# The orthogonal matrices of the scan attention: their iteration moved from a stage of its own into the two sorted expert stages of layer two

### What is the reference?

```python
    # layer two, experts (called twice, before and after the layer's attention)
    for e in range(E):
        he = jax.nn.gelu(flat @ w1[e].T + b1[e], approximate=False)
        oe = he @ w2[e].T + b2[e]
        out = jnp.where((assign == e)[:, None], oe, out)
    ...
    # layer three, attention
    def polar_orth(W):
        u, s, vt = jnp.linalg.svd(W.astype(jnp.float32), full_matrices=False)
        return u @ vt
    ...
        P1 = polar_orth(Wp1).astype(x.dtype)
        P2 = polar_orth(Wp2).astype(x.dtype)
        def combine(left, right):
            z = left @ P1.T + right @ P2.T
            return rms(z)
        h = jax.lax.associative_scan(combine, seq, axis=1)
```

### What does the change do?

The polar stage is gone. Its 24 turns are run in two halves of 12 inside the two `L1` sorted stages (`POLAR`: 12 turns with the first coefficients; then 4 with the first and 8 with the second), on TensorE behind the ranking matmuls and ahead of the first block's turn, on VectorE behind the block table and ahead of the first weight copies. The first half loads the matrices and does the scaling, and stores its state to a new DRAM tensor `PX`; the second loads `PX` and stores `PT`. The load of the matrices, or of the state, stands on SyncE's list ahead of the row groups. GpSimd's power stands ahead of its wait for the slots. The PSUM tiles `psH` and `psO` of the blocks hold the iteration's products. `stage_L1_ffn` becomes `stage_L1_ffn_first` and `stage_L1_ffn_second`, which differ in the new argument `part`. The removed lines are those of `polar` and its call; the others are these:

```diff
-def polar(nc, name, W, PT):
...
+POLAR = [[(0, 12)], [(0, 4), (1, 8)]]
...
-def sorted_moe(nc, name, W, kind, X, S, full):
+def sorted_moe(nc, name, W, kind, X, S, full, part=None):
...
+            pw0 = st.sb("pw0", [128, 2, 2, 128])
+            px = st.sb("px", [128, 2, 2, 128])
+            pa = st.sb("pa", [128, 2, 128])
+            pb = st.sb("pb", [128, 2, 128])
+            pc = st.sb("pc", [128, 2, 128])
+            aI = st.sb("aI", [128, 2, 128])
+            psq = st.sb("psq", [128, 128])
+            prows = st.sb("prows", [128, 2])
+            ptot = st.sb("ptot", [128, 2])
+            pinv = st.sb("pinv", [128, 2])
...
+        if not normed_here:
...
+            RUNS = POLAR[part]
+            POLAR_STEPS = sum(count for _, count in RUNS)
...
                     sp.dma_start(gb[:, 1], W["L1_ln2_b"].to_broadcast([128, D])).then_inc(const_in, 16)
+                    if part == 0:
+                        sp.dma_start(pw0[:], W["P_w"].rearrange("(m t) p c -> p m t c", t=2)).then_inc(polar_in, 16)
+                    else:
+                        sp.dma_start(px[:], S["PX"].rearrange("p (m t c) -> p m t c", m=2, t=2)).then_inc(polar_in, 16)
                     tiles = S["H"].rearrange("(t g p) c -> g p t c", t=GT, p=128)
...
                                  ).then_inc(xs_in[n], 16)
+                if not normed_here:
+                    sp.wait_ge(polar_x, 2 * (1 + POLAR_STEPS))
+                    if part == 0:
+                        sp.dma_start(S["PX"].rearrange("p (m t c) -> p m t c", m=2, t=2), px[:]).then_inc(polar_out, 16)
+                        sp.wait_ge(polar_out, 16)
+                    else:
+                        for m in range(2):
+                            sp.dma_start(S["PT"][m], px[:, m, 1]).then_inc(polar_out, 16)
+                        sp.wait_ge(polar_out, 32)
...
                         pool.tensor_tensor(rstd[:, r], vare[:, r], half[:, r], ALU.pow).then_inc(rstd_done, 1)
+                if part == 0:
+                    pool.wait_ge(total_copied, 1)
+                    pool.tensor_tensor(pinv[:], ptot[:], half[:, 0:2], ALU.pow).then_inc(inv_done, 1)
                 pool.wait_ge(slots_done, 1)
...
                 pe.matmul(psR[:, 256:512], ones[:], flat, start=True, stop=True).then_inc(ranked, 1)
+                if part == 0:
+                    pe.wait_ge(rows_summed, 1)
+                    pe.matmul(psL[:, 0:2], ones[:], prows[:], start=True, stop=True).then_inc(total_ready, 1)
+
+                def gram(n, m):
+
+                    pe.wait_ge(polar_x, n + 1 + m)
+                    pe.matmul(psH[m][:, 0:128], px[:, m, 0], px[:, m, 0], start=True, stop=True).then_inc(gram_ready, 1)
+
+                def square(n, m):
+                    pe.wait_ge(gram_copied, n + 1 + m)
+                    pe.matmul(psH[m][:, 128:256], pa[:, m], pa[:, m], start=True, stop=True).then_inc(square_ready, 1)
+
+                def apply(n, m):
+                    pe.wait_ge(poly_ready, n + 1 + m)
+                    pe.matmul(psO[m][:, 0:128], px[:, m, 1], pb[:, m], start=True, stop=True)
+                    pe.matmul(psO[m][:, 128:256], pb[:, m], px[:, m, 1], start=True, stop=True).then_inc(step_ready, 1)
+
+                if not normed_here:
+                    first = 0
+                    for _, turns in RUNS:
+                        with pe.Fori(first, first + turns) as i:
+                            for f in (gram, square, apply):
+                                for m in range(2):
+                                    f(i * 2, m)
+                        first += turns
+                    pe.wait_ge(polar_x, 2 * (1 + POLAR_STEPS))
...
                         a.copy(yT[:, q % 2], psX[q % 2][:]).then_inc(turned_taken, 1)
+
+                if part == 0:
+                    a.wait_ge(total_ready, 1)
+                    a.copy(ptot[:], psL[:, 0:2]).then_inc(total_copied, 1)
...
                     link(v.tensor_copy(rows[:, :, D:SROW], bc(pack[:, TID:TID + AT], SROW - D)))
+                    if part == 0:
+                        v.wait_ge(polar_in, 16)
+                        for m in range(2):
+                            link(v.tensor_tensor(psq[:], pw0[:, m, 0], pw0[:, m, 0], ALU.mult))
+                            link(v.tensor_reduce(prows[:, m:m + 1], psq[:], AX.X, ALU.add))
+                        v.sem_inc(rows_summed, 1)
                 v.wait_ge(ranked, 1)
...
                 v.tensor_scalar(which[:], eb[0:1], 7.0, None, ALU.min).then_inc(which_done, 1)
+
+                if not normed_here:
+                    if part == 0:
+                        v.wait_ge(inv_done, 1)
+                        for m in range(2):
+                            v.tensor_scalar(px[:, m], pw0[:, m], pinv[:, m:m + 1], None, ALU.mult).then_inc(polar_x, 1)
+                    else:
+                        v.wait_ge(polar_in, 16)
+                        v.sem_inc(polar_x, 2)
+                    for ph, (ca, _, _) in enumerate((QUINTIC, CUBIC)):
+                        v.tensor_scalar(aI[:, ph], ident[:], ca, None, ALU.mult).then_inc(scaled, 1)
+                    v.wait_ge(scaled, 2)
+                    first = 0
+                    for ph, turns in RUNS:
+                        _, cb, cc = (QUINTIC, CUBIC)[ph]
+                        with v.Fori(first, first + turns) as i:
+                            n = i * 2
+                            for m in range(2):
+                                v.wait_ge(gram_ready, n + 1 + m)
+                                v.tensor_copy(pa[:, m], psH[m][:, 0:128]).then_inc(gram_copied, 1)
+                            for m in range(2):
+                                v.wait_ge(gram_copied, n + 1 + m)
+                                v.scalar_tensor_tensor(out=pc[:, m], in0=pa[:, m], scalar=cb, in1=aI[:, ph], op0=ALU.mult,
+                                                       op1=ALU.add).then_inc(scaled, 1)
+                            for m in range(2):
+                                v.wait_ge(square_ready, n + 1 + m)
+                                v.wait_ge(scaled, n + 3 + m)
+                                v.scalar_tensor_tensor(out=pb[:, m], in0=psH[m][:, 128:256], scalar=cc, in1=pc[:, m], op0=ALU.mult,
+                                                       op1=ALU.add).then_inc(poly_ready, 1)
+                            for m in range(2):
+                                v.wait_ge(step_ready, n + 1 + m)
+                                v.tensor_copy(px[:, m].rearrange("p t c -> p (t c)"), psO[m][:, 0:256]).then_inc(polar_x, 1)
+                        first += turns
...
-def stage_L1_ffn(nc, W, X, S):
+def stage_L1_ffn_first(nc, W, X, S):
     positions(nc, "a1", W, X, S)
-    sorted_moe(nc, "m1", W, "L1", X, S, S["Xfull"])
+    sorted_moe(nc, "m1", W, "L1", X, S, S["Xfull"], 0)
+
+
+def stage_L1_ffn_second(nc, W, X, S):
+    positions(nc, "a1", W, X, S)
+    sorted_moe(nc, "m1", W, "L1", X, S, S["Xfull"], 1)
...
 def stage_L2_attn(nc, W, X, S):
-    polar(nc, "po", W, S["PT"])
     prep(nc, "p6", W, X, S["XNT"])
...
-STAGES = [stage_L0_ffn, stage_L0_attn, stage_L0_ffn, stage_L1_ffn, stage_L1_attn, stage_L1_ffn,
+STAGES = [stage_L0_ffn, stage_L0_attn, stage_L0_ffn, stage_L1_ffn_first, stage_L1_attn, stage_L1_ffn_second,
           stage_L2_ffn, stage_L2_attn, stage_L2_ffn, stage_L3_ffn, stage_L3_attn, stage_L3_ffn]
...
+        "PX": nc.dram_tensor("PX", [128, 512], F32).ap(),
```

More of the change, by code:

```diff
@@ L3863, in sorted_moe @@
         y_done = st.sem("y_done")
+        if not normed_here:
+            polar_in = st.sem("polar_in")
+            rows_summed = st.sem("rows_summed")
+            total_ready = st.sem("total_ready")
+            total_copied = st.sem("total_copied")
+            inv_done = st.sem("inv_done")
+            polar_x = st.sem("polar_x")
+            gram_ready = st.sem("gram_ready")
+            gram_copied = st.sem("gram_copied")
+            square_ready = st.sem("square_ready")
+            scaled = st.sem("scaled")
+            poly_ready = st.sem("poly_ready")
+            step_ready = st.sem("step_ready")
+            polar_out = st.sem("polar_out")
+            RUNS = POLAR[part]
+            POLAR_STEPS = sum(count for _, count in RUNS)
         NCN = 4 if normed_here else 6
```

107 lines of the change are left out of this document (removed).

### What did one profiled run look like?

One profiled execution on the slowest core, in us unless ns is written; L12 is line 12 of the kernel. 1 busy time (PEld: TensorE's weight loads), 2 busy tenths in 40 slices (PEclk: granted clock), 3 DMA queues, 4 the chain that ended last, 5 costly groups with the idle time before them and its releaser, 6 DMA issues. The chain is left out here.

```text
span 5256.8 us, 79067 instructions
## 1 busy us (share of the span) xinstructions
PE 3657.2 (70%) x27066; PEld 2286.8 (44%) x27066; DVE 2491.2 (47%) x6270; ACT 1679.8 (32%) x3293; POOL 1787.7 (34%) x2262
## 2 busy tenths in 40 slices
PE   6918999999793846499995864365545471888655
PEld 4804666666591634134342553264235350222234
DVE  4423544555452644354542553335344722777671
ACT  1702434444271212254442211040104110565411
POOL 4851222220384435333321434550016151121114
PEclk9956977999896975699997885577657655999855
DMA  4536877887342022222312003331023242111124
GB/s 146 77 85 195 260 212 212 240 255 227 124 84 38 8 70 42 61 60 58 75 36 62 5 25 81 91 52 43 14 98 55 84 110 82 53 58 61 62 80 93
DMA packets 475895, 496.06 MB, mean 94 GB/s; under 512 B 46070, under 2 KB 435900, under 8 KB 473244
## 3 DMA queue, kind: packets, MB, share of 16 engines
q1 hardware_dynamic: 389244, 417.77, 27.1%
q0 software_dynamic: 82816, 67.11, 8.2%
q10 hardware_dynamic: 3456, 6.29, 0.3%
HBM read 289.58 MB, written 226.64 MB: 98 GB/s over the span
## 5 line engine op out<-in xcount | busy, mean ns | idle before, releaser
L3711 DVE CUSTOM_DVE_ANT_0 a_t<-a_psR,a_pos 128x512 f32<-128x512 f32 x512 | 332.2, 686 | 196.4 <-DMA a_pos<-PR 68.0
L3604 ACT ACTIVATE a_pT<-a_psR 128x1024 f32<-128x1024 f32 x256 | 262.1, 1024 | 475.0 <-PE a_psR L3518 475.0
L1704 DVE TENSOR_REDUCE a_mx<-a_psR 128x2 f32<-128x1024 f32 x256 | 300.9, 1219 | 98.2 <-PE a_psR L1543 87.6
L1635 ACT ACTIVATE a_pT<-a_psR 128x1024 f32<-128x1024 f32 x256 | 260.9, 1024 | 218.3 <-PE a_psR L1561 214.9
L3512 PE MATMUL a_psR<-a_ident,a_t 128*128 128x128 f32 x2048 | 316.0, 304 | 8.6 <-ACT a_pT L3604 7.2
L3512 PEld LDWEIGHTS a_psR<-a_ident,a_t 128*128 128x128 f32 x2048 | 248.7, 154 | 97.2 <-issue 53.7
L3907 POOL DMA_INDIRECT X<-m_ys,m_xi x156 | 248.5, 1593 | 72.6 <-issue 45.2
L4369 POOL DMA_INDIRECT X<-m_ys,m_xi x156 | 245.8, 1576 | 54.6 <-issue 44.9
L3404 POOL CAST a_mz<-a_mx 128x8 bf16<-128x8 f32 x64 | 13.9, 218 | 702.4 <-DVE a_mx L3711 635.5
L3720 DVE COPY a_rp<-a_psR 128x766 f32<-128x766 f32 (+1 forms) x128 | 113.7, 888 | 249.6 <-PE a_psR L3473 240.3
L1230 DVE TENSOR_REDUCE a_mx<-a_psR 128x1 f32<-128x512 f32 (+1 forms) x256 | 147.4, 618 | 174.3 <-PE a_psR L1012 173.8
(11 more groups left out here) (561 smaller groups left out, 9216.3 us busy)
## 6 DMA issues: line engine op xcount, KB each, us to landing
PR<-a_rp SPq DMA_DIRECT2D x96, 766.0 KB, 5.7
a_pos<-PR SPq DMA_DIRECT2D x64, 768.0 KB, 6.7
a_pos<-PR SPq DMA_DIRECT2D x64, 512.0 KB, 6.3
XS<-in_XS_fill_dram SPq DMA_DIRECT2D x8, 2574.0 KB, 13.1
m_xs<-XS SPq DMA_DIRECT2D x32, 528.0 KB, 5.5
a_spreadi<-INV SPq DMA_DIRECT2D x32, 512.0 KB, 8.2
PR<-a_rp SPq DMA_DIRECT2D x32, 510.0 KB, 5.3
r_wgu<-in_L_wgu_dram SPq DMA_DIRECT2D x64, 192.0 KB, 2.5
```

Of the source, the lines that this page charges most:

```text
L1635: a_.activation(pT[:, n % PTB, 2 * pair:2 * pair + 2], psR[x % RING][:], ACT.Exp).then_inc(exp_done, 1)
L1704: v.tensor_reduce(mx[:, u // 4 % 2, u % 4, 2 * pair:2 * pair + 2], psR[x % RING][:], AX.X, ALU.max, negate=True).then_inc(max_done, 1)
L3604: a_.activation(pT[:, n % PTB, 2 * pair:2 * pair + 2], psR[ring["T", n, pair] % RING][:], ACT.Exp).then_inc(exp_done, 1)
L3711: v.tensor_tensor_reduce(out=t[:, n % 4, g], in0=psR[ring["S", n, pair] % RING][:, e], in1=pos[:, it, g], scale=1.0, scalar=-3e38, op0=ALU ...
```

### How fast was the old version?

| | us |
|---|---|
| median of three runs | 5255.31 |
| lowest, highest of them | 5224.6, 5304.37 |
| profiled execution | 5258.47 |
| span of that execution | 5256.8 |

### What was predicted before the run?

It took no one engine as the bound, but a row of stages with barriers, each worth its length. -88.56 + 2 x (0 + 1.0 + 1.0) = -84.6 us gave 5171 us for a median, range 5134 to 5204.

### Faster or slower?

Run time went down by 1.3%.

The changed kernel takes 5168.7 us (median of four runs, 5137.5 to 5180.9) against 5240.0 for the kernel before in the same comparison (5207.9 to 5304.4): a ratio of 0.987, 95% interval 0.983 to 0.992, which is 43 to 91 us. A second comparison gave 0.990 (0.985 to 0.995). The ratios leave out runs that took over 1.5% longer than the fastest run of their kernel. The forecast was 5171 us. That it was met within 3 us is in part luck: the medians differ by 71 us and not by the 84.6 forecast, and the kernel before came out 15 us under the 5255.3 from which the forecast was counted.

The account below looks back on a forecast made before the run.

Parts of the forecast that it names:

- The removed stage: The whole polar stage, from its first load to the next stage's first load, goes: -88.56 us.
- The loop at 0: Twelve turns per sorted stage, 39.5 us, end before the first block needs TensorE and VectorE: 0, bounds 0 and 2.8 us.
- The start in the first stage at 0: Loading and scaling the matrices in the first sorted stage hides before the scatter, 7.2 us of cover: 0, at most 7.6 us.
- The added load at +1.0 us a stage: The new 256 KB load ahead of row groups and fill delays each sorted stage 1.0 us, bounds 0.4 and 1.5.
- VectorE against GpSimd at +1.0: Scatters starting during the loop's two-SBUF-operand VectorE instructions wait for them: 1.0 us per sorted stage, bounds 0 and 10.
- The 2.19 us row: Profile row of a GpSimd indirect add started inside a two-SBUF-operand VectorE instruction: 2.19 us against 1.55, 0.64 us lost.
- The clock at 0: TensorE's granted clock is back at 0.50 when the sorted stages' blocks start, as now: no gain, no loss.
- The lock in both directions: In the sorted stages each of 24 c instructions waits out a 0.96 us scatter: 13.5 us per stage, 5194 us; chance 0.13.
- the alternation: Scatter and loop exclude each other altogether, the first block 46.3 us late in each sorted stage: 5259 us; chance 0.03.
- The clock rival: The sorted stages' blocks begin at 2.4 GHz and stay there, some 15 us per stage gained: 5141 us; chance 0.06.

Follow-up runs that it names:

- The late load: Changed kernel with the 256 KB load behind the fill and weights, not ahead of the row groups: scatter starts 34.88 us into the first stage, 22.06 into the second.
- the load alone: Kernel before with only the 256 KB load of the matrices added, ahead of the row groups in both sorted stages: scatter starts at 21.86 and 22.10 us.
- The long vector instructions: Changed kernel without turns, 24 long VectorE instructions beside the scatter instead (products in the first stage, copies in the second): stages lose 1.0 and 1.4 us.

### Why the forecast held, term by term

*The removed stage*, 88.56 us. Right: it is gone whole, and took 88.65 in the second profile of the kernel before.

*The loop at 0.* Right, and for the reason given. In this profile it took 40.8 us where the working had 39.5: the second turn took 4.36 us after 4.31 and the third still 3.43, before the clock was at its upper level; from the fourth on 3.145. The cover was 10.65 us, and without turns the stage is as long.

*The start in the first stage at 0.* Right: the slots were ready at 1932.18, the scatter began at 1939.55, 7.4 us of cover where 7.2 were counted. The late load shows what stood behind it: 12 us.

*The added load at +1.0 us a stage.* Wrong in sign. The step took the fill for a stream that ends later by the added bytes over the stretch's 270 GB/s. By the load alone it is -1.1 and -0.9 us: the fill's packets do come some 0.3 us later on average, but the fill ends with its last packet, and the straggler of the kernel before is gone, for a cause that the runs leave open. The bounds (0.4 to 1.5) left out a gain without a reason.

*VectorE against GpSimd at +1.0.* Mis-sized: 0.0 within 0.3. The 2.19 us row stands beside products of 1.23 us; the loop's c instruction takes 0.28, and five scatters of the first stage that began inside one, with 0.04 to 0.12 us of it left, took 0.95 or 0.96. The long vector instructions show that a wait of this kind exists, and not what it would cost beside another loop.

*The clock at 0.* Right: 0.66 from 1975 to 1980, 0.50 from there to the end.

So by the stages the sum should have been -90.5 and was -84.6; the load, +2.0 that were -1.9, and the contention, +2.0 that were 0, make the difference. The median came out nearer to the forecast than the sum deserves, and the measured difference of 71 us further from it: a median of this kernel carries more than those 6 us of its own.

*The rivals.* The lock in both directions falls with c at 282 ns, the alternation with turns of 3.145 us beside a pace of 1.267. The clock rival had half its condition right: without a pause the blocks begin at 2.4 GHz, but without further products they did not stay there. Its price was wrong: 15 us a stage were some 3 for the first lot, and 0.95 for a later lot with products in it, because it took TensorE's busy share for its share of the path. What sets a lot's time is a chain through VectorE's normalisation, here at the first border of lots in the changed kernel: VectorE waits for GpSimd's power, normalises, and only then makes the weight copy for which ScalarE has waited 6.33 us and TensorE behind it.

```profile
2005.73 1.67 POOL L3857 TENSOR_TENSOR m_rstd<-m_vare,m_half 128x8 f32<-128x8 f32 x1 [25.96 <-DVE m_vare L4180]
2007.43 2.14 DVE L4183 TENSOR_SCALAR m_ys<-m_ys,m_mv,m_rstd 128x128 f32<-128x128 f32 x8 [1.79 <-POOL m_rstd L3857]
...
2010.87 1.23 DVE L4186 TENSOR_TENSOR m_ys<-m_ys,m_gb 128x1024 f32<-128x1024 f32 x1
...
2012.46 0.37 ACT L4015 ACTIVATE m_h<-m_psH,m_wg 128x128 f32<-128x128 f32 x1 [6.33 <-DVE m_wg L4151]
```

### What carries over to other kernels?

A serial loop on two engines was free here inside another stage's transfer, as it ended before the rows came back and its instructions did not hold the transfer up; both have to be looked at. Count that cover from the first instruction that the loop delays to the first that waits for the data. Then look at what the loop leaves behind it, such as a clock level. Where a term is smaller than the spread of whole runs, compare stage by stage, from one fixed event to the next, across several profiles: here 183.1 us from first scatter to end repeated within 0.3 us, while whole times of the changed kernel differed by up to 80. And where one instruction is put beside another to see what it costs, give it a length that does not fit the other's pace, or the two fall into step.

### What did the runs show of the hardware beside that?

The granted clock of an untouched stage differs between executions: 0.78 to 0.91 in the attention of layer zero, 116 us from the shortest to the longest, more than the whole change. TensorE's upper level outlasted the loop by less, the longer TensorE stood still ahead of the first block: without a pause it fell 7.9 and 11.3 us into the blocks, after 0.52 us of idle 5.1, after 0.79 us 3.9 and after 1.89 us 1.7 us into them. Since it fell without a pause too, a pause is not the whole cause; with one more product in each turn it held for 21 us and more in three stages out of four, where TensorE had stood still for at most 0.46 us, and was lost at once in the fourth, after 2.17 us. And a 256 KB load beside a fill of 2.6 MB made that fill land about 1 us earlier, whether it stood ahead of it or behind it: what went was the one packet that straggled by 1.2 to 2.3 us without the load.
